# Squares of the sums taken ahead of the bank's release, and another order of VectorE's work in the GCN products

**Trace summary.** How to read it: one execution, slowest core, us unless ns; L and a number is a source line. 1 busy time by engine, 2 the same in 40 slices (tenths; PEclk the granted TensorE clock), 3 DMA queues, 4 the chain that set the end, 5 groups by cost and what they waited for, 6 DMA issues and landing times. The chain is left out here.

```text
span 6755.2 us, 128767 instructions
## 1 busy us (share of the span) xinstructions
PE 4561.5 (68%) x24989; PEld 3617.7 (54%) x24990; DVE 4313.5 (64%) x13250; ACT 2434.9 (36%) x6867; POOL 4184.6 (62%) x4446
## 2 busy tenths in 40 slices
PE   5777775669779966546787766566666666246567
PEld 3555554558668855435665554344444444145545
DVE  6877775347436634863787888666666666665358
ACT  2655555327542057315211741111111111022149
POOL 7777772005675657657555777677777777257730
PEclk9888888989889977558998976677777777577579
DMA  2222224769879966976898677422222222133358
GB/s 55 78 74 74 74 74 136 224 188 384 285 222 356 320 204 216 327 245 208 290 311 269 204 237 224 125 71 69 69 69 70 70 70 70 39 105 110 84 193 289
DMA packets 631225, 1145.01 MB, mean 170 GB/s; under 512 B 126508, under 2 KB 135236, under 8 KB 630724
## 3 DMA queue, kind: packets, MB, share of 16 engines
q1 hardware_dynamic: 328484, 599.11, 26.1%
q0 software_dynamic: 133280, 236.29, 13.7%
q10 hardware_dynamic: 169344, 308.36, 13.5%
HBM read 650.35 MB, written 492.93 MB: 169 GB/s over the span
## 5 line engine op out<-in xcount | busy, mean ns | idle before, releaser
L522 PE MATMUL agg_bank<-agg_msgs,agg_onehot 128*128 x7840 | 1381.8, 334 | 744.1 <-DVE agg_onehot L467 599.5
L522 PEld LDWEIGHTS agg_bank<-agg_msgs,agg_onehot 128*128 128x128 f32 x7840 | 1205.9, 236 | 964.6 <-issue 961.8
L385 POOL DMA_INDIRECT agg_msgs<-near,agg_rows x1176 | 1213.4, 1032 | 501.9 <-issue 311.5
L467 DVE TENSOR_TENSOR agg_onehot<-iota,rel 128x512 f32<-128x512 f32 x1176 | 810.1, 689 | 825.8 <-PE agg_bank L522 393.3
L568 ACT ACTIVATE agg_kept<-agg_bank 128x512 f32<-128x512 f32 x392 | 232.1, 592 | 1142.2 <-PE agg_bank L522 1139.9
L385 POOL DMA_INDIRECT agg_msgs<-y,agg_rows x392 | 402.2, 1026 | 213.4 <-PE agg_bank L522 107.9
L382 POOL DMA_INDIRECT agg_weight<-weights,agg_rows x392 | 411.6, 1050 | 117.3 <-issue 101.7
L1514 POOL DMA_INDIRECT mlp_xs<-in_x,mlp_rows x392 | 406.8, 1038 | 116.7 <-issue 115.8
L522 PE MATMUL agg_bank<-agg_weighted,agg_onehot 128*128 x1568 | 321.1, 377 | 220.8 <-DVE agg_onehot L467 199.0
L1835 POOL DMA_INDIRECT by_source<-score_line,score_places x392 | 388.6, 991 | 125.6 <-issue 117.4
L1514 POOL DMA_INDIRECT mlp_xd<-in_x,mlp_rows x392 | 388.5, 991 | 116.1 <-issue 111.9
(11 more groups left out here) (358 smaller groups left out, 11793.1 us busy)
## 6 DMA issues: line engine op xcount, KB each, us to landing
sums<-agg_kept ACTq DMA_DIRECT2D x490, 256.0 KB, 2.4
agg_first<-start ACTq DMA_DIRECT2D x294, 256.0 KB
messages<-mlp_m SPq DMA_DIRECT2D x98, 256.0 KB
agg_first<-in_x ACTq DMA_DIRECT2D x98, 256.0 KB
agg_msgs<-messages SPq DMA_DIRECT2D x98, 256.0 KB, 2.9
l_z<-sums SPq DMA_DIRECT2D x98, 256.0 KB, 4.8
x<-l_o POOLq DMA_DIRECT2D x98, 256.0 KB
near<-l_near_o SPq DMA_DIRECT2D x98, 256.0 KB
```

Source lines behind the costliest of these rows:

```text
L385: pool.indirect_dma_start(msgs[:, j, :], None, table[:, :], bass.IndirectOffsetOnAxis(ap=rows[:, third, j:j + 1], axis=0)).then_inc(sm[f"g ...
L467: nc.vector.tensor_tensor(onehot[:, j, :, :], k.iota[:, 0:P].unsqueeze(1).to_broadcast([P, Q, P]), k.rel[:, ds(i * (4 * Q) + j * Q, Q)].un ...
L522: t.matmul(bank[:, column[q], :], onehot[:, j, q, :], messages[:, slot[q], :], start=False, stop=True, skip_group_check=True)\
```

**Timings so far.**

| | before |
|---|---|
| median of 3 runs | 6750.19 us (6742.27 to 6756.85) |
| profiled execution, time | 6756.85 us |
| profiled execution, span | 6755.2 us |
| granted TensorE clock, mean | 0.79 |
| PE busy | 4561.5 us (68%) |
| VectorE (DVE) busy | 4313.5 us (64%) |
| ScalarE (ACT) busy | 2434.9 us (36%) |
| GpSimd (POOL) busy | 4184.6 us (62%) |

**Computes.**

```python
# layer 1 (SAGE), called twice:
agg = segment_sum(h[src], dst);  mean = agg / max(deg, 1)[:, None]
h = h @ W_self + mean @ W_neigh + b
x = _layernorm(x + layer1)          # needs the sum of squares of each row
# layer 2 (GCN), called twice:
h = x @ W                            # then relu between the two
msg = h[src] * norm[:, None]
out = segment_sum(msg, dst) + b
x = _layernorm(x + layer2)
# _layernorm(x): (x - mean(x)) / sqrt(var(x) + 1e-5), over the 128 features
```

**Modification.** In `empty`, ScalarE takes the four squares right after the eviction, from the PSUM bank and no longer from `kept`, and the signal `emptied` is given by the last square; the refill and the store wait for it. The semaphore `squared` and its waits go, the row normalisation waits for `emptied`, and the sink of the squares has one buffer in place of two. Apart from that, VectorE's steps of the GCN products (agg3) run in the order keep, floor, copy, add in place of copy, floor, keep, add.

```diff
@@ aggregate @@
-                    ... "emptied", "weighted", "squared"])
+                    ... "emptied", "weighted"])
-            beside.allocate(nc, ctx, out, [sm[f"written{u}"] for u in range(BANKS)], sm["squared"])
+            beside.allocate(nc, ctx, out, [sm[f"written{u}"] for u in range(BANKS)], sm["emptied"])
         if squares is not None:
-            square_sink = sb("square_sink", [P, 2, Q, C])
+            square_sink = sb("square_sink", [P, Q, C])
@@ aggregate, empty @@
                     if not isinstance(i, int) or i > 0:
                         act.wait_ge(sm[f"written{u}"], i * 16)
-                        if squares is not None:
-                            act.wait_ge(sm["squared"], g - (BANKS - 1))
                     act.wait_ge(sm["summed"], act.value_load(k.done_i[0:1, ds(g, 1)], min_val=1, max_val=STEPS + SHIFT))
                     for q in range(Q):
                         if scale is not None:
                             last = a.activation(kept[:, u, q, :], bank[:, u * Q + q, :], ACT.Relu if floor else ACT.Copy, scale=scale[:, ds(g * Q + q, 1)])
                         elif q == 0:
                             last = a.activation(kept[:, u, :, :], bank[:, u * Q:(u + 1) * Q, :], ACT.Copy)
+                    if squares is not None:
+                        for q in range(Q):
+                            last = a.activation(square_sink[:, q, :], bank[:, u * Q + q, :], ACT.Square, accum_out=squares[:, ds(g * Q + q, 1)])
                     last.then_inc(sm["emptied"], 1)
                     act.wait_ge(sm["emptied"], g + 1)
                     if not last_round or g + BANKS < GROUPS:
...
                         load_first(g + 2 * BANKS, u)
-                    if squares is not None:
-                        if not isinstance(g, int) or g >= 2:
-                            act.wait_ge(sm["squared"], g - 1)
-                        for q in range(Q):
-                            last = a.activation(square_sink[:, u % 2, q, :], kept[:, u, q, :], ACT.Square, accum_out=squares[:, ds(g * Q + q, 1)])
-                        last.then_inc(sm["squared"], 1)
@@ RowNormalise, root @@
-                dve.wait_ge(self.squared, b * DEEP + width // Q)
+                dve.wait_ge(self.emptied, b * DEEP + width // Q)
@@ GcnProducts, vector @@
         def step(i, u):
-            for lag, what in ((2, copy), (4, floor), (6, keep), (6, add)):
+            for lag, what in ((6, keep), (4, floor), (2, copy), (6, add)):
                 if live(*before_by(i, u, lag)):
                     what(*before_by(i, u, lag))
```

More of the change, by code:

```diff
@@ L297, in aggregate @@
     sm = phase(nc, name, [f"gathered{j}" for j in range(loads)] + [f"written{u}" for u in range(BANKS)] + [f"before{u}" for u in range(BANKS)]
-               + [f"weight{u}" for u in range(RING // Q)] + ["rows", "pass_pool", "pass_dve", "arrived", "hot", "tallied", "tally_c", "tally_to_pe", "tally_offset", "onehot", "summed", "zeros", "cleared", "ready", "emptied", "weighted", "squared"])
+               + [f"weight{u}" for u in range(RING // Q)] + ["rows", "pass_pool", "pass_dve", "arrived", "hot", "tallied", "tally_c", "tally_to_pe", "tally_offset", "onehot", "summed", "zeros", "cleared", "ready", "emptied", "weighted"])
     with ExitStack() as ctx:
@@ L666, in __init__, with allocate @@
                         + ["turned", "copied", "near", "self", "kept", "added"])
-    def allocate(self, nc, ctx, sums, summed_up, squared):
+    def allocate(self, nc, ctx, sums, summed_up, emptied):
         def sb(nm, shape, dt=F32):
@@ L800, in __init__, with allocate @@
                         + ["bias", "centred", "root", "out", "plain"])
-    def allocate(self, nc, ctx, sums, summed_up, squared):
+    def allocate(self, nc, ctx, sums, summed_up, emptied):
         def sb(nm, shape, dt=F32):
             return ctx.enter_context(nc.sbuf_tensor(f"{self.name}_{nm}", shape, dt))
-        self.sums, self.summed_up, self.squared = sums, summed_up, squared
+        self.sums, self.summed_up, self.emptied = sums, summed_up, emptied
         self.z, self.o = sb("z", [P, DEEP, Q, C]), sb("o", [P, DEEP, Q, C])
```

**After the run.** Slower: a run takes 0.97% more time than it did.

| | before | after |
|---|---|---|
| median | 6750.80 us (6742.27 to 6756.85, 4 runs) | 6811.34 us (6809.70 to 6831.06, 4 runs) |
| profiled execution, time | 6756.85 us | 6839.71 us |
| profiled execution, span | 6755.2 us | 6838.1 us |
| granted TensorE clock, mean | 0.79 | 0.792 |

The change makes the kernel slower: ratio 1.0097, 95% interval 1.0076 to 1.0119, or 61 us.

What follows compares the result with a forecast made beforehand. ScalarE was taken to pace the early stretches of agg2 and agg4. Agg2 44, agg4 40, stage ends 2, less 10 for agg3, sum to 76 us: 6826 us, shaded to 6820, range 6770 to 6855.

Steps and rivals of the forecast that it cites:

- That the squares had covered a gap: Agg2 and agg4, early: squares hide the next count's register load and semaphore waits; moved ahead of the refill, nothing covers them.
- Where it costs: ScalarE paces the early stretches of agg2 and agg4, about 67 groups each; later stretches are edge-bound, costing some 2 us.
- Its size: Longer ScalarE cycle over 67 early groups: agg2 plus 0.65 us each, 44 us; agg4 plus 0.6 us each, 40 us.
- Two terms of the new cycle: ScalarE per group in agg2 and agg4: eviction 0.60, squares 1.20 and wait 0.2 us; then a gap of 1.50 us.
- the gap of 1.50 us: ScalarE's time from refill to eviction in agg3, where no squares follow; assumed for agg2 and agg4 after the change.
- The gain in agg3: VectorE's new order in agg3 fills the addition's wait for the product, 14.4 us in all; 10 us taken back.
- The strongest way to the other side: Early stretches: four banks' slack hides ScalarE's longer cycle, store waits for nothing new, agg3 keeps 14 us: 6735 us; faster 0.06.

**Why the prediction was right on the whole, and where two of its steps failed.**

The measured outcome, 61 us slower, has two causes that add up: the squares' new place costs 43 us (the kernel with that part alone took 6795.55 us, against 6752.25), and VectorE's new order in agg3 costs 21 us (6773.22 us with that part alone). The prediction, 6820 us, came near, from one cause that was sized too large (84 us for 43) and one whose sign was wrong (10 us taken back where 21 were lost). These errors, 41 us too much and 31 too little, nearly cancel, so that the total came within 10 us is luck.

**That the squares had covered a gap was right, and is the main cause.** It said that the register load of the next group's count and the semaphore waits had been hidden behind the squares, and that nothing would cover them once the squares went ahead of the refill. The timeline after shows it: after the refill ScalarE is idle 1.24 us until the eviction, where the idle time was 0.73 us and ended at a square. In the early stretches of both stages each eviction now starts 0.05 us after the last instruction of ScalarE's sequencer, so that TensorE holds up none of them. With the count loaded right behind the last square and all else of the squares part kept, the idle time was 0.65 us and the time 6746.28 us, 49 us less. In that kernel the refill of the bank still began 1.76 us after the eviction did, against 0.71 before; so what cost was ScalarE's longer cycle, and the bank's later return cost a few us at most, as far as the runs show.

The Trainium skill's page "Perfetto Trace Analysis", section "DVE / Act Engine Instruction (TENSOR_ADD, Activation, etc)", states that the sequencer pushes an instruction into a wait queue and is then free to decode the next. By that rule sequencer work costs nothing while the engine still has queued work, and the traces agree: the same load of a count, 283 ns in median after and 282 before in early agg2, ran beside the squares before and stood in an idle gap after.

**Where it costs was right.** The early stretches of agg2 and agg4 were said to be paced by ScalarE and the later ones not. Up to group 64, agg2 took 290 us after and 263 before, agg4 258 and 237. From there on they took 337 and 330, and 327 and 333, no loss that is clear of what traces of the same code differ by (330 to 335 us in agg2).

**Its size was too large: 84 us were forecast for the two stages, 43 were measured.** Agg2 was given 44 of them and agg4 40; in the traces agg2 is 34 us longer and agg4 15. The forecast took 4.75 us for the cycle of agg2 and 4.1 for agg4; they were 4.36 and 3.80 us (before 3.94 and 3.54, where it had about 4.1 and 3.5). Two terms of the new cycle were too large. Eviction, squares and the wait for them were taken as 2.0 us; they took 1.80 us on average in agg2 and 1.69 in agg4, since the first square starts before the eviction is written out and the squares are 0.25 us apart in place of 0.29. That is the whole miss of agg4's cycle. And the gap of 1.50 us was read from a group of agg3. It fits agg4, with 1.53 us on average, but in agg2 it was 1.30 us. What differs is the load of the count: 283 ns in the median in early agg2, 499 in early agg4, and 556 in agg3 up to 3250 us of the trace before. Why the same load takes longer there stays open. In early agg4 it took 283 ns before, beside the squares, so part of the gap in agg4 is that the load itself became slower.

**The gain in agg3 had the wrong sign: 10 us were taken back, 21 were lost.** VectorE's steps there are the copy of the transposed sums out of PSUM, the floor (bias and relu of TensorE's first products), the keep (scaling of TensorE's second products) and the addition. The prediction saw the addition wait for the product that the keep makes just ahead of it, 14.4 us in all, and let the new order fill that. It did fill it: the wait is gone. That alone is worth little: the order copy, keep, floor, add fills the same wait, and the kernel with it took 6748.38 us against 6752.25. And the step asked only what VectorE waits for, and not who waits for VectorE. The transposes of TensorE write two PSUM tiles in turn, so the transposes of a group wait for the copy of the group two before it, and VectorE makes this copy in the very same step of the pipeline. With the copy first, that is done early. With the copy third, it comes after the keep, and the keep waits for the products that end TensorE's step before. That closes a circle, and the timeline of the changed kernel shows one turn of it:

```profile
3418.59 0.69 DVE L1024 TENSOR_TENSOR l2p_near_o<-l2p_pN,inv_root 128x512 f32<-128x512 f32 x1 [0.96 <-PE l2p_pN L990]
3419.20 0.74 DVE L1017 TENSOR_SCALAR l2p_hT<-l2p_pH,l2p_b 128x512 f32<-128x512 f32 x1
3419.85 0.68 DVE L1010 COPY l2p_sT<-l2p_pT 128x512 f32<-128x512 f32 x1
...
3420.59 0.66 PE L974 MATMUL l2p_pT<-ident,l2p_s 128*128 128x128 f32 x4 [1.25 <-DVE l2p_sT L1010]
3421.08 1.02 PE L982 MATMUL l2p_pH<-l2p_sT,l2p_w 128*128 128x512 f32 x2
3421.94 1.05 PE L990 MATMUL l2p_pN<-l2p_w,l2p_hT 128*128 128x128 f32 x8
...
3423.25 0.69 DVE L1024 TENSOR_TENSOR l2p_near_o<-l2p_pN,inv_root 128x512 f32<-128x512 f32 x1 [1.07 <-PE l2p_pN L990]
```

Keep, floor and copy, then transposes, hidden products and near products, then the next keep: 4.66 us (3423.25 less 3418.59), and in each turn TensorE stands still for 1.25 us until the copy is done and VectorE for about 1 us until the products are. Over the stage the copies are 4.65 us apart (451.3 us for 97), before 4.40 (426.8 for 97). In all, the transposes wait 121.5 us for the copy and the keep 98.3 us for the products. With the order copy, keep, floor, add the transposes waited 1.0 us for the copy in all, and nothing was lost: it is the copy's place behind the keep and the floor that costs, and not that the keep comes ahead of the floor. That it is the keep of these two is argued from the waits (the floor waits under 3 us in all) and was not run by itself.

**The strongest way to the other side didn't come about.** It had slack in the four banks hide ScalarE's longer cycle. It doesn't. The banks absorbed the delay of the refill, or nearly all of it, as the kernel with the count loaded early shows, but they can't absorb a longer cycle of the engine that paces the stretch.

**What to carry to other kernels.**

Before moving an operation of an engine, ask what its sequencer does meanwhile: filler work that sits between a refill and the next wait can hide loads of registers and other work of the sequencer, and if it has to move, move that with it. A delay of a buffer's return and a longer cycle of the pacing engine are different things; with four buffers here the first cost a few us at most, and the second nearly all. And before reordering the steps of a software pipeline on one engine, list for each step who waits for it as well as what it waits for: a step that frees a buffer with two copies belongs ahead of the one that waits for the engine which is to fill it.

**What the runs showed of the hardware.**

ScalarE's squares with accumulation of 128x128 elements took 293 ns in median from SBUF, with starts 0.29 us apart, and 284 ns from PSUM, with starts 0.25 us apart; the readout of the accumulator took 186 ns and 217 ns. The Trainium skill's page "Perfetto Trace Analysis", section "Optimizing Scalar/DVE Operations", states an access overhead of some 93 ns for ScalarE on SBUF and some 51 ns on PSUM. By those figures squares would be about 0.04 us closer together from PSUM, an estimate; the trace agrees, with 0.25 us against 0.29.

The load of one count into a register of ScalarE's sequencer took 275 ns at the least. With the squares ahead of the refill it took 283 ns in the median in early agg2 and 499 in early agg4, where it had taken 283 beside the squares. With the load right behind the last square it took 282 in early agg4 again.

With the count loaded early, the squares ahead of the refill and read from PSUM, the evictions of early agg2 were 3.78 us apart, less than the 3.94 us of before, but the time of the kernel was level with before within its interval.
